# A graph network on one core: attention vectors folded into the weights ahead, value tiles, degrees and merging moved

## The diff under test

- L0: the value products leave the projection and are issued inside the first three steps of attention, in place of 16 products of `keep_warm`; VectorE adds the bias to them after units 1 and 3.
- L1 and L2: during the experts before, the attention vectors are multiplied into the weights (`attention_weights`). One product then gives `es` of all heads, repeated in each group of 32 rows (`ES`), and `ed` comes as extra columns of the value product. Two heads at a time are spread from different row groups of 32, with three PSUM slots, and the value tiles stand between the pairs. GpSimd and ScalarE wait for single heads and tiles, `keep_warm` shrinks from 28 products to 9, and a small exponential on ScalarE stands ahead of the layer.
- Degrees come from a VectorE sum over `C` in the experts of L0; `CT` is scaled there too.
- Turning `w2` and merging it with `w_gcn` moves behind the two experts of L2; 38 products of `keep_warm` stand where it was.

```diff
+            def scale_counts():
+
+                power(dinv[:, :], deg[:, :], R, deg_known, 1, dinv_ready)
+                pool.wait_ge(ct_copied, T)
+                pool.dma_start(WG, a["l3_wg"]).then_inc(in_graph_w, 16)
+                pool.dma_start(W31, a["l3_w"][:, 0, :, :]).then_inc(in_graph_w, 16)
+                pool.dma_start(W2T, a["l3_w"][:, 1, :, :]).then_inc(in_graph_w, 16)
...
+                pool.wait_ge(dinv_ready, 1)
+                for s in range(T):
+                    pool.tensor_scalar(CT[:, s, :], CT[:, s, :], dinv[:, s:s + 1], None, ALU.mult)\
+                        .then_inc(ct_scaled, 1)
...
+                if q == 0:
+                    scale_counts()
...
+                    if t == 0:
+                        if name == "l1":
+                            pool.wait_ge(es_scaled, h + 1)
+                        elif h % 2 == 0:
+                            pool.wait_ge(es_done, 4 + h // 2 + 1)
+                        else:
+                            pool.wait_ge(es_done_v, h // 2 + 1)
...
+                    if name == "l2" and h == 2:
+
+                        pool.tensor_tensor(Z[:, t, :], Z[:, t, :], row("bias2", D), ALU.add).then_inc(residual_ready, 1)
...
-            log_count_and_source("l2", LNC2)
-            pool.dma_start(GQK[:, :, :, :], a["l3_w"]).then_inc(in_graph_w, 16)
...
-                if scored:
+                if values:
+
                     for p in range(units // 2 + 3):
+                        if p == 2:
+                            values(4)
                         if p < units // 2:
                             score_pair(p)
-
-                        keep_warm(PS[:, 4, 256:384], 12 if p == 0 else 4 if p == 1 else 0)
+                        if p == 0:
+                            values(0)
+                            values(1)
+                        if p == 1:
+                            values(2)
                         if 1 <= p <= units // 2:
                             turn_probs(2 * p - 2)
+                        if p == 1:
+                            values(3)
+                        if p == 2:
+                            values(None)
                         if p >= 4 and p % 2 == 0:
...
                 for k in range(units + 2):
-                    keep_warm(PS[:, 4, 256:384], 28 if k == 0 else 0)
+                    keep_warm(PS[:, 4, 256:384], 9 if k == 0 else 0)
...
-                for t in range(T):
+                pe.wait_ge(qk_done, 4 * i + 4)
...
+            def l0_attention(i):
+                def values(t):
+
+                    if t is None:
+                        pe.wait_ge(vs_done, T * i + T)
+                        return
                     if t >= 2:
                         pe.wait_ge(vs_done, T * i + (t - 1))
                     for c in range(KC):
                         last = pe.matmul(Y[t % 2][0:R, :], XT[:, c, t * R:(t + 1) * R], GVS[:, c, :],
                                          start=(c == 0), stop=(c == KC - 1))
                     last.then_inc(vs_ready, 1)
...
+            def attention_weights(name, k):
+
+                w = GAT_W[name]
+                space = PS[:, 4, :]
+                pe.wait_ge(in_graph_w, 128)
+                for m in range(KC):
+                    for c in range(KC):
+                        last = pe.transpose(space[:, m * D + c * 128:m * D + (c + 1) * 128], w[:, c, m * 128:(m + 1) * 128],
+                                            ident[:, :])
+                last.then_inc(w_turned, 1)
+                pe.wait_ge(w_copied, k + 1)
+                pe.wait_ge(ad_ready, k + 1)
+                for m in range(KC):
+                    for c in range(KC):
+                        last = pe.matmul(space[:, m * (P + 8):(m + 1) * (P + 8)], WTR[:, c, m * 128:(m + 1) * 128],
+                                         ADX[:, c, :], start=(c == 0), stop=(c == KC - 1))
+                last.then_inc(wa_ready, 1)
+
+            def gat(name, n, k, vbase):
 
                 heads = HEADS[name]
-                dh = D // heads
+                w = GAT_W[name]
+                ES = QT[:, 0, :]
+                slots = [H[0], H[1], flat[:, 3072:4096]]
                 pe.wait_ge(xt_ready, 2 * n + 2)
-                pe.wait_ge(in_graph_w, wload)
-                for t in range(T):
+                pe.wait_ge(wa_copied, 2 * k + 2)
+                wide(H[0], [WAX[:, c, :] for c in range(KC)], [XT[:, c, :] for c in range(KC)], P, es_rows)
...
-                for m in range(KC):
-                    wide(H[m], [w[:, c, m * 128:(m + 1) * 128] for c in range(KC)],
-                         [XT[:, c, :] for c in range(KC)], P, qk_ready)
-                pe.wait_ge(qk_done, qbase + 2)
...
-                for t in range(T):
-                    for c in range(KC):
-                        last = pe.matmul(G1[0:R, t * 8:t * 8 + heads], QT[:, c, t * R:(t + 1) * R],
-                                         AD[:, c, 0:heads], start=(c == 0), stop=(c == KC - 1))
-                last.then_inc(ed_ready, 1)
...
-                for h in range(heads):
-                    if h >= 2:
-                        pe.wait_ge(es_done, esbase + h - 1)
...
-                    wide(H[h % 2], [AB[r, h // per, :]], [QT[r, h // per, :]], R, es_ready)
+
+                values(0)
+                values(1)
+                pe.wait_ge(es_rows_copied, k + 1)
+                for pair in range(heads // 2):
+                    for lo, wd in SPLITS:
+                        for h in (2 * pair, 2 * pair + 1):
+                            if h >= 3 and lo == 0:
+                                if name == "l1":
+                                    pe.wait_ge(es_done, h - 2)
+                                elif (h - 3) % 2 == 0:
+                                    pe.wait_ge(es_done, 4 + (h - 3) // 2 + 1)
+                                else:
+                                    pe.wait_ge(es_done_v, (h - 3) // 2 + 1)
+                            u, j = divmod(h, 4)
+                            g = slice(32 * j, 32 * j + 32)
+                            last = pe.matmul(slots[h % 3][0:R, lo:lo + wd], AB[g, u, :], ES[g, lo:lo + wd],
+                                             start=True, stop=True)
+                            if lo > 0:
+                                last.then_inc(es_ready, 1)
+                    if 2 + pair < T:
+                        values(2 + pair)
...
-            turn(Z, TURN["l1g"], ln_out, OUTS["l1g"] + 1, 40)
...
+            attention_weights("l1", 0)
+            turn(Z, TURN["l1g"], ln_out, OUTS["l1g"] + 1, 30)
...
-            turn(Z, TURN["l2g"], ln_out, OUTS["l2g"] + 1, 40)
...
-            pe.wait_ge(tile_out, (LAYERS + 2) * T)
...
-                    last = pe.transpose(Y[m][:, D + c * 128:D + (c + 1) * 128], GQK[:, 1, c, m * 128:(m + 1) * 128],
...
-            for t in range(T):
-                for k in range(T):
-                    last = pe.matmul(G1[0:R, 448 + t:449 + t], CT[:, k, t * R:(t + 1) * R], ones[:, 0:1],
-                                     start=(k == 0), stop=(k == T - 1))
-            last.then_inc(deg_ready, 1)
...
-            for m in range(KC):
-                for c in range(KC):
-                    pe.matmul(Y[m][:, 0:D], GVS[:, c, D + m * 128:D + (m + 1) * 128], GVS[:, c, 0:D],
...
-            last.then_inc(merged, 1)
-            keep_warm(PS[:, 0, 0:128], 8)
-
+            attention_weights("l2", 1)
+            turn(Z, TURN["l2g"], ln_out, OUTS["l2g"] + 1, 30)
+            gat("l2", TURN["l2g"], 1, 20)
+
+            keep_warm(PS[:, 0, 0:128], 38)
...
-            keep_warm(PS[:, 6, 256:384], 30)
+            keep_warm(PS[:, 6, 256:384], 32)
             pe.wait_ge(xt_ready, 2 * TURN["l2f"] + 2)
-            pe.wait_ge(merged_out, 3)
...
+            pe.wait_ge(y_free, 2 * T + 2)
+            for m in range(KC):
+                for c in range(KC):
...
+            keep_warm(PS[:, 0, 0:128], 5)
+            pe.wait_ge(w2_copied, KC)
+            pe.wait_ge(b2_spread, 1)
...
             turn(Z, TURN["l3g"], ln_out, OUTS["l3g"] + 1, 30)
...
+            pe.wait_ge(merged_out, 3)
...
-            def gat(name, n, qbase, esbase):
+            def attention_weights(name, k):
...
+                act.activation(WTR, PS[:, 4, :].rearrange("p (c d) -> p c d", c=KC), ACT.Copy).then_inc(w_copied, 1)
...
+                made = PS[:, 4, 0:KC * (P + 8)].rearrange("p (c d) -> p c d", c=KC)
+                act.activation(WAX[:, :, :], made[:, :, 0:P], ACT.Copy).then_inc(wa_copied, 1)
...
+                act.activation(scrap[:, :], half[:, 0:1], ACT.Exp)
...
                 for h in range(HEADS[name]):
-                    act.wait_ge(es_ready, esbase + h + 1)
...
+                    if name == "l2" and h % 2 == 1:
+                        continue
...
+                act.wait_ge(es_done, {"l1": 4, "l2": 8}[name])
+                if name == "l2":
+                    act.wait_ge(es_done_v, 4)
...
```

(161 more changed lines are left out.)

96 lines of the change are left out of this document (30 added, 66 removed).

## The computation

```
L0, three times: score = (q[dst] . k[src]) / 8 for 4 heads; softmax over the edges of dst
                 out = sum(alpha * v[src]) + x @ Ws + bs;  batch norm and relu between the layers
L1 (4 heads) and L2 (8 heads), each:
                 z = x @ W;  es = z . a_src;  ed = z . a_dst        (per head)
                 e = leaky_relu(es[src] + ed[dst]); softmax over the edges of dst; out = sum(alpha * z[src])
L2 adds self loops, a bias, x and a layer norm
L3:              h = relu(batchnorm(x @ w1.T + b1)) @ w2.T + b2;  out = gcn_norm(counts + I) @ (h @ w_gcn.T) + b_gcn
experts of L0, L1, L3: top 2 of 8 per node;  experts of L2: one pair, chosen from the mean of all nodes
```

## Where the time went without the edit

| | us |
|---|---|
| kernel, median of 3 runs (lowest, highest) | 1249.34 (1247.47, 1253.48) |
| the profiled execution, its own time / its span | 1255.08 / 1253.2 |
| PE busy (share of the span) | 1117.5 (89%) |
| PEld busy | 962.9 (77%) |
| DVE busy | 559.2 (45%) |
| ACT busy | 415.4 (33%) |
| POOL busy | 220.9 (18%) |
| chain that ended last, share of PE / DVE / issue | 74% / 13% / 3% |

### One profiled run, no edit

The page is one execution under the profiler, slowest core; times in us unless marked ns, Lnnn a source line. Parts: engine busy times, 40 slices in busy tenths (PEclk is TensorE's granted clock), DMA queues, the critical chain, the costliest instruction groups (busy, mean ns, idle before and its releaser), DMA issues.

```text
span 1253.2 us, 21390 instructions
## 1 busy us (share of the span) xinstructions
PE 1117.5 (89%) x7736; PEld 962.9 (77%) x7736; DVE 559.2 (45%) x1745; ACT 415.4 (33%) x983; POOL 220.9 (18%) x197
## 2 busy tenths in 40 slices
PE   9999898989989999786799999687769988999995
PEld 9898575766789999665689999565558767888884
DVE  8998562534643001448640002337763245422223
ACT  1001472644533433148224442156631100122220
POOL 2000400000022000435130003245532210300003
PEclk9999999999989999889979999766657989899998
DMA  6000000000028998100068995000001000777772
GB/s 183 1 1 1 34 2 5 29 0 9 2 84 291 325 312 293 42 17 2 1 232 316 315 329 157 1 1 1 2 17 57 12 1 1 248 244 273 250 276 75
DMA packets 40984, 139.07 MB, mean 111 GB/s; under 512 B 9465, under 2 KB 24057, under 8 KB 29907
## 3 DMA queue, kind: packets, MB, share of 16 engines
q1 hardware_dynamic: 31744, 124.28, 28.2%
q0 software_dynamic: 9168, 13.83, 3.9%
HBM read 125.42 MB, written 12.61 MB: 110 GB/s over the span
## 4 chain that ended last, share of the span: by engine, by line
PE 74%; DVE 13%; POOL 3%; ACT 3%; DMA 3%; issue 3%; POOLq 0%; SPq 0%; DVEq 0%; ACTq 0%
PE PS L905 16%; PE PS L926 12%; PE PS L696 8%; PE PS L660 6%; PE PS L637 6%; PE PS L645 5%; PE PS L710 5%; PE PS L686 3%; POOL VS L536 3%; PE PS L761 2%; DMA slot_results<-row_space 2%; DVE WA L1386 2%; PE PS L853 1%; PE PS L815 1%; PE PS L949 1%
## 5 line engine op out<-in xcount | busy, mean ns | idle before, releaser
L905 PE MATMUL PS<-XB,WA 128*128 128x128 f32 (+1 forms) x1904 | 238.5, 284 | 3.3 <-ACT XB L1171 1.3
L905 PEld LDWEIGHTS PS<-XB,WA 128*128 128x128 f32 (+1 forms) x1904 | 229.5, 191 | 14.9 <-issue 8.0
L926 PE MATMUL PS<-WB,HT 128*128 128x256 f32 x748 | 173.5, 382 | 0.0
L926 PEld LDWEIGHTS PS<-WB,HT 128*128 128x128 f32 x748 | 136.7, 190 | 21.6 <-issue 5.8
L696 PE MATMUL PS<-ident,WB 125*125 125x125 f32 x600 | 112.9, 328 | 38.0 <-DVE WA L1386 22.8
L645 PE MATMUL PS<-ident 128*128 128x128 f32 x1018 | 133.1, 295 | 5.3 <-POOL ident L481 2.2
L645 PEld LDWEIGHTS PS<-ident 128*128 128x128 f32 x1018 | 129.8, 210 | 7.3 <-issue 2.2
L696 PEld LDWEIGHTS PS<-ident,WB 125*125 125x125 f32 x600 | 89.9, 222 | 58.4 <-issue 54.0
L1186 ACT ACTIVATE HT<-PS,WA 128x128 f32<-128x128 f32 x272 | 85.2, 365 | 145.4 <-PE PS L905 145.4
L1683 DVE COPY row_space<-PS 128x256 f32<-128x256 f32 x45 | 19.1, 425 | 239.2 <-PE PS L926 238.0
L1096 ACT ACTIVATE WB<-WB,nmx 125x625 f32<-125x625 f32 x120 | 97.5, 812 | 79.1 <-DVE nmx L1380 44.3
(11 more groups left out here) (313 smaller groups left out, 1286.4 us busy)
## 6 DMA issues: line engine op xcount, KB each, us to landing
WB<-in_l_w SPq DMA_DIRECT2D x34, 1024.0 KB
WA<-in_l_w SPq DMA_DIRECT2D x17, 1364.0 KB, 6.1
WA<-in_l_w SPq DMA_DIRECT2D x17, 1030.0 KB, 5.5
WA<-in_l_w SPq DMA_DIRECT2D x17, 1028.0 KB, 5.1
WB<-in_l_w SPq DMA_DIRECT2D x17, 640.0 KB
slot_results<-row_space SPq DMA_DIRECT2D x45, 128.0 KB, 5.4
row_space<-slot_rows SPq DMA_DIRECT2D x42, 128.0 KB, 2.1
slot_rows<-KT SPq DMA_DIRECT2D x1, 2176.0 KB, 22.9
```

What stands on the lines that cost most here:

```text
L905: last = pe.matmul(HB[j % 2][0:w, k * SLOTS:(k + 1) * SLOTS], WA[s][:, f * n1 + at:f * n1 + at + w], XB[:, s, f, :], start=(f == 0), stop= ...
L926: last = pe.matmul(YB[:, 0:D], HT[0:w, m, 0:SLOTS], WB[s][0:w, m * D:(m + 1) * D], start=(m == 0), stop=(m == len(hid) - 1))
```

## Forecast, written ahead of the run

TensorE was taken to bound the whole span, with PE or VectorE mostly waiting for work queued ahead where the change acts. Gains 10 + 8 + 16 + 9.5 - 3 = 40.5 us gave 1209 us, range 1195 to 1223.

## Measured

The kernel now needs 3.5% less time.

The changed kernel took 1207.52 us (median of 4 runs, 1205.89 to 1210.26), the kernel before 1251.41 us beside it (4 runs). The ratio is 0.9653 with a 95% interval of 0.9616 to 0.9691, so the change takes about 44 us away. The profiled execution took 1208.7 us, with a span of 1206.5 us and a mean granted TensorE clock of 0.919. Its span is 46.7 us under that of the profiled execution before, somewhat more than the medians differ, so gains by stage add up to a little too much.

The account below looks back on a forecast made before the run.

Parts of the forecast that it names:

- L0, 10 us, because most value products only move: Value products move into attention's ramp, mostly paid again there: about 5.5 us gained in first layer, 2.5 in each other.
- L1, 8 us to the first unit on VectorE, which then sets the pace: Way into L1: about 15 us instead of 22.9 to VectorE's first unit, 8 us less; VectorE then sets the pace.
- L2, 16 us to the first turning: Way into L2, projections to first turning: 20 us instead of 36.2, so 16 us less.
- The mean, 9.5 us, because the choice of the experts hangs on it: Behind L2, the mean's products no longer wait for degrees and merging; expert choice and fetch follow: about 9.5 us go.
- Merging behind the experts, at most 1 us of cost: Merging moved behind L2's experts falls into a VectorE chain and costs at most 1 us.
- Work added to the expert blocks, 2 us allowed: Work added to the expert blocks should mostly hide; 2 us of cost allowed.
- The feared lower clock: Fewer dummies lower the granted clock; L0's layers, some 210 us, half again as long: +105 us, 1314 us; slower 0.02.

## Afterwards

### Why the prediction was right, and where its steps missed

The forecast was 1209 us with a range of 1195 to 1223; the kernel took 1207.5 us. The main cause of the gain is work that stood in line ahead of the engine that was waited for: the way into L1 and L2 (9.4 and 18.4 us in the traces), the products of the mean behind L2 (9.0 us), and the value products of L0 (9.7 us). For L0 and the mean it is shown by undoing: with the value products of L0 put back the kernel took 1216.8 us (+9.3), with the merging ahead of the mean put back as well 1229.7 us (+12.8 more). What was left, mostly L1 and L2 with the folded vectors, is still 22.0 us under the kernel before; L1 and L2 themselves were not undone, and their share is read from the traces. Step by step:

- **L0, 10 us, because most value products only move.** The sum held: 9.7 us by the traces (0.9, 4.4 and 4.4), 9.3 us with the products put back. The split did not. The first layer was to gain 5.5 us and gained 0.9: TensorE waited 1.9 us for VectorE, which had just added to the log counts, and the granted clock of the next 8.9 us read 0.62. With eight dummy products in that wait it read 1.00, and the layer took 74.7 us instead of 77.0. The other two layers were to gain 2.5 us each and gained 4.4. That the sum came out so near is luck.
- **L1, 8 us to the first unit on VectorE, which then sets the pace.** The way in gained 9.4 us. The units behind it took 2.5 us longer in that execution (67.9 against 65.4). From 541 to 556 us the granted clock read 0.50 and TensorE was busy 13.68 of 15.00 us, VectorE 12.02, so VectorE did not set the pace there. Other executions of the same L1 code took 63.4 to 67.9 us.
- **L2, 16 us to the first turning.** It gained 18.4 us. Fewer dummies alone, tried in the kernel before, gave 5.5 of them, and 5.9 us of the kernel's time. The other 12.9 are the folded weights, the new order and the clock, which no run separates. The forecast had the clock only as a risk, but it gained here: of the four pairs of spread heads, three ran at a granted clock of 0.50 before and took 3.04 us each, the first at 0.92 and 1.37 us, while all ran at 1.00 after and took 1.33. That is some 4 us for the clock (an estimate: 1.37 us more for each of three pairs at half the clock). In the profiled execution 4.5 us were given back: the units of L2 took 119.5 us instead of 115.0. One addition of VectorE took 2.38 us instead of 0.43 beside GpSimd's addition to X, which the change had moved there. Every trace of this code has one VectorE instruction held up so, and none did with that addition put back ahead of the units. The other 2.6 us stand in the first tile (32.6 us from the first turning to its addition to Z, 30.0 before), where two other executions of the same code took 30.0 and 30.1 us. So the first part belongs to the change and the second varies from one execution to the next. The units took 116.8 to 120.4 us in four executions of this L2 code, and 114.1 and 115.0 us in two of the old.
- **The mean, 9.5 us, because the choice of the experts hangs on it.** It came 9.0 us sooner, and the experts behind it 8.6 us sooner.
- **Merging behind the experts, at most 1 us of cost.** This step had the wrong sign. The merging does fall into VectorE's chain, and it keeps TensorE busy up to the turning for L3: that turning took 1.23 us instead of 2.35, and the way to L3's router 34.3 us instead of 37.1, a gain of 2.8 us.
- **Work added to the expert blocks, 2 us allowed.** No cost shows: the expert stages of L0 and L1 were 2.0 us shorter each in the changed kernel's trace. Over all executions they took 171.9 to 177.8 us, so this is not an effect that can be told from the spread.

The misses cancelled, and that the total came within 2 us of the forecast is partly luck: the gain was larger than forecast at the ways in (27.8 us instead of 24) and at the merging, while the units of L1 and L2, for which the forecast had no term, took 7.0 us longer in the profiled execution. The feared lower clock came in places, a few us each, and not over L0 as a whole: its three layers read 0.93, 0.98 and 1.00, against 0.98, 0.98 and 1.00 before.

### What to carry to other kernels

Ask of a stage which engine is waited for first, and count everything that stands in line ahead of its first instruction; weight-only products, dummies and work for a later stage can leave that line even when they must still be done. When work moves, look also at what it leaves behind: TensorE idle before the next stage can have a price, here 3.8 us ahead of L3, and moved work can fill that time in place of dummies. Where a chain of small products alternates with another engine, compare executions by that stretch's granted clock before crediting a change with it.

### What the runs showed of the hardware

- A wait of 1.9 us in a stretch that had read a granted clock of 1.00 was followed by 8.9 us at 0.62 on average; with the wait filled it read 1.00.
- After 4.64 us without a product, ten instructions of a turning ran at a granted clock of 0.50 and took 2.35 us; right behind other products they ran at 1.00 and took 1.23 us.
- In L2's units TensorE is busy in about 70% of the time (83.91 of 119.40 us) and still meets both levels, 1.2 and 2.4 GHz: in the units shown, one turning follows the other after 2.38 us at a granted clock of 0.50 and after 1.77 us at 1.00.
- GpSimd adding over 125x1280 numbers (2.89 us) held a VectorE instruction that began after it until about its end: an addition over 125x256 at 2.38 us instead of 0.43, or a step on 125x8 numbers at 2.89 us instead of 0.16.
- In the kernel before, a pair of spread heads in L2, eight instructions of the same shapes, took 1.37 us at a granted clock of 0.92 and 3.04 us at 0.50.
